# A fourth shared group ahead of the experts in a routed mixture of experts, with x's rows added by VectorE

**Profiler page.** The page is one execution under the profiler, slowest core; times in us unless marked ns, Lnnn a source line. Parts: engine busy times, 40 slices in busy tenths (PEclk is TensorE's granted clock), DMA queues, the critical chain, the costliest instruction groups (busy, mean ns, idle before and its releaser), DMA issues.

```text
span 605.2 us, 9649 instructions
## 1 busy us (share of the span) xinstructions
PE 573.5 (95%) x2594; PEld 280.5 (46%) x2594; DVE 412.2 (68%) x899; ACT 317.7 (53%) x607; POOL 194.1 (32%) x259
## 2 busy tenths in 40 slices
PE   5999999968799998999998999999999999999997
PEld 1224746526344443344443444444445556564646
DVE  2588779887576666576665766676526969696755
ACT  2647985655476766576675666666532222222220
POOL 0000000024332322222343543452108868585400
PEclk9999999989899999999999999999999999999999
DMA  8959986662999999999999999999648696969531
GB/s 285 401 180 368 318 287 230 202 223 71 207 222 225 289 227 228 238 228 288 230 239 224 256 256 263 253 235 246 184 153 287 202 348 196 342 188 345 148 121 70
DMA packets 175681, 143.76 MB, mean 238 GB/s; under 512 B 119888, under 2 KB 136272, under 8 KB 175632
## 3 DMA queue, kind: packets, MB, share of 16 engines
q1 hardware_dynamic: 164832, 107.75, 66.9%
q0 software_dynamic: 10800, 35.40, 21.4%
HBM read 88.19 MB, written 27.00 MB: 190 GB/s over the span
## 4 chain that ended last, share of the span: by engine, by line
PE 49%; DMA 12%; SPq 12%; DVE 11%; ACT 8%; issue 5%; POOL 1%; DVEq 0%; ACTq 0%; POOLq 0%
PE bank L1162 19%; PE bank L1179 11%; PE bank L1226 10%; PE bank L1240 6%; SPq L398 5%; SPq L403 4%; DMA htx<-in_xT 4%; PE bank L1141 4%; DMA htx<-in_w_up 2%; ACT wexp L592 2%; DMA area<-gs_t 2%; SPq L391 2%; DMA htx<-xrow 1%; DMA area<-in_x,idx_e 1%; DVE htx L1034 1%
## 5 line engine op out<-in xcount | busy, mean ns | idle before, releaser
L1240 PE MATMUL bank<-wexp,area 128*128 x426 | 103.3, 379 | 7.4 <-DMA area<-gs_t 7.1
L1162 PE MATMUL bank<-htx,swgu 128*128 128x512 f16 x480 | 104.6, 379 | 0.0
L1226 PE MATMUL bank<-wexp,xb 128*128 x432 | 99.2, 379 | 2.6 <-DMA xb<-xb 2.1
L1226 PE MATMUL bank<-wexp,htx 128*128 x420 | 97.8, 384 | 3.1 <-DMA htx<-xrow 2.8
L512 POOL DMA_INDIRECT area<-in_x,idx_e x71 | 70.8, 997 | 11.3 <-POOL idx_e L508 9.3
L551 POOL DMA_INDIRECT wexp<-slot_rows,idx_c x64 | 68.3, 1066 | 15.3 <-issue 10.8
L1162 PEld LDWEIGHTS bank<-htx,swgu 128*128 128x128 f16 x480 | 46.7, 98 | 56.7 <-issue 1.0
L1162 PE MATMUL bank<-xb,swgu 128*128 128x512 f16 x288 | 64.4, 385 | 5.7 <-DVE gs_t L969 5.4
L1240 PEld LDWEIGHTS bank<-wexp,area 128*128 128x128 f16 x426 | 40.7, 98 | 60.5 <-issue 14.2
L508 POOL COPY idx_e<-slot_tok 128x1 int32<-128x1 int32 x71 | 19.6, 277 | 149.5 <-DVE xb L981 58.1
L1226 PEld LDWEIGHTS bank<-wexp,xb 128*128 128x128 f16 x432 | 41.6, 98 | 55.4 <-issue 7.2
(11 more groups left out here) (158 smaller groups left out, 705.9 us busy)
## 6 DMA issues: line engine op xcount, KB each, us to landing
slot_rows<-area SPq DMA_DIRECT2D x71, 256.0 KB
htx<-in_xT SPq DMA_DIRECT2D x6, 1024.0 KB, 8.6
area<-in_x SPq DMA_DIRECT2D x20, 256.0 KB, 6.1
out_dram<-area SPq DMA_DIRECT2D x20, 256.0 KB, 4.6
wexp<-in_w_gate SPq DMA_DIRECT2D x9, 512.0 KB, 4.8
wexp<-in_w_up SPq DMA_DIRECT2D x9, 512.0 KB, 6.0
area<-in_w_down SPq DMA_DIRECT2D x9, 512.0 KB, 5.8
wexp<-in_xT SPq DMA_DIRECT2D x4, 1024.0 KB, 13.9
```

Source lines behind the costliest of these rows:

```text
L1162: last = mm(ps[b][:, :], swgu[:, which, wp, k, m * P:(m + 1) * P], xhl[:, xp, k, :], start=n == 0, stop=n == 3 * KH - 1)
L1226: last = mm(ps_gu[b][:, :], xts[b][:, xp * KH + k, :], w, start=n == 0, stop=n == 3 * KH - 1)
L1240: last = mm(ps_y[b][:, :], hts[:, b, hp * KM + m, :], w, start=n == 0, stop=n == 3 * KM - 1)
```

**Old kernel.**

| what | value |
|---|---|
| time, median of three runs | 608.78 us (600.93 to 609.71) |
| profiled execution | 606.98 us, span 605.2 us |
| TensorE matmuls, busy | 573.5 us (95%) |
| VectorE, busy | 412.2 us (68%) |
| ScalarE, busy | 317.7 us (53%) |
| GpSimd, busy | 194.1 us (32%) |
| moved by DMA | 143.76 MB, mean 238 GB/s |

**Task.**

```python
logits = (x @ wt.T + repeat(g @ wg.T)) / 2
topk_w, topk_idx = top_k(softmax(logits), 2)
topk_w = topk_w / topk_w.sum(-1, keepdims=True)
gp = leaky(einsum('th,ehm->etm', x, w_gate))      # slope 0.01, E 8, M 256
up = einsum('th,ehm->etm', x, w_up)
y_all = einsum('etm,emh->eth', gp * up, w_down)
y = (y_all of the two chosen * topk_w).sum
p = leaky(x @ sw_gate) * (x @ sw_up) @ sw_down    # 512 wide
out = x + y + p
```

**Modification.** EARLY goes from 3 to 4, while `acc` keeps three homes of rows (HOMES): the rows of group 0 are written to the output once they are ready, group 3 takes their home, and in the last late group the rows of group 0 are read back and combined. x's rows are loaded into a home ahead of its group's down product, and VectorE adds the product from PSUM to them; ScalarE's copies and GpSimd's additions are gone. All four late groups combine eight tiles of rows. The orders in which weights are measured and split are rewritten for sixteen parts in place of twelve, the slot map goes from the middle of the second group's down product to the start of the third group, the homes of the router's x, of two transposed gathers, of the transposed h and of one staged chunk move, and the first loads to be measured no longer wait for the router.

The diff, cut to its core:

```diff
-EARLY = 3
+EARLY = 4
+HOMES = 3
...
-MEASURE_A = [[gu(0)], [], [gu(2)], [gu(3)], [], [gu(7)], [], [], [], [], [], []]
-MEASURE_B = [[dn(0)], [gu(1), dn(1)], [dn(2)], [], [dn(6)], [dn(7)], [], [], [], [], [], []]
-MEASURE_DOWN = [[dn(3), gu(4), dn(4), gu(5), dn(5)], [], []]
-HIGH_A = [[], [SD], [], [], [], [], [dn(0)], [dn(1)], [gu(4)], [], [dn(5)], [dn(6)]]
-HIGH_B = [[], [], [], [], [], [gu(0)], [gu(1)], [gu(2)], [dn(4)], [gu(5)], [gu(6)], []]
-HIGH_DOWN = [[], [dn(2), gu(3), dn(3)], []]
-LOW_A = [[], [SD], [], [], [], [], [], [], [], [], [], []]
-LOW_B = [[], [], [], [], [], [], [gu(0), dn(0)], [gu(1)], [dn(3), gu(4)], [dn(4), gu(5)], [dn(5), gu(6)], [dn(6)]]
-LOW_DOWN = [[], [dn(1), gu(2), dn(2), gu(3)], []]
+MEASURE_A = [[gu(1)], [gu(2)], [gu(3)], [gu(4)], [gu(6)], [gu(7)]] + [[]] * 10
+MEASURE_B = [[dn(1)], [dn(2)], [dn(3)], [dn(4)], [dn(6)], [dn(7)]] + [[]] * 10
+MEASURE_DOWN = [[gu(5), dn(5)], [], [], []]
+HIGH_A = [[], [SD], [], [], [], [], [dn(0)], [dn(1)], [], [], [], [dn(4)], [], [], [], []]
+HIGH_B = [[], [], [], [], [], [gu(0)], [gu(1)], [gu(2)], [gu(3)], [dn(3)], [gu(4)], [gu(5)], [dn(5), gu(6)], [dn(6)], [], []]
+HIGH_DOWN = [[], [dn(2)], [], []]
+LOW_A = [[], [SD]] + [[]] * 14
+LOW_B = [[], [], [], [], [], [], [], [gu(0), dn(0)], [dn(1), gu(2)], [dn(2), gu(3)], [dn(3), gu(4)], [dn(4), gu(5)],
+         [dn(5), gu(6)], [dn(6)], [], []]
+LOW_DOWN = [[], [gu(1)], [], []]
...
         xts = [home.bitcast(F16).rearrange("p (k t) -> p k t", k=2 * KH)
-               for home in (xb[:, 1024:1536], xb[:, 1536:2048], htx[:, 3072:3584], htx[:, 3584:4096])]
+               for home in (xb[:, 1024:1536], xb[:, 1536:2048], area1[:, 1024:1536], area1[:, 1536:2048])]
-        hts = area1[:, 1024:2048].bitcast(F16).rearrange("p (b k t) -> p b k t", b=U, k=2 * KM)
+        hts = htx[:, 3072:4096].bitcast(F16).rearrange("p (b k t) -> p b k t", b=U, k=2 * KM)
...
@@ SyncE
             def load_to_measure(n):
-                if n == gu(0):
-                    sp.wait_ge(lt_mm, NG)
-                    sp.wait_ge(xsq_act, NG // 2)
-                    sp.wait_ge(xsq_dve, NG // 2)
...
+            def store_rows(g):
+                sp.wait_ge(p_ok, (g + 1) * TPG)
+                sp.dma_start(out[g * GT:(g + 1) * GT, :].rearrange("(t p) h -> p t h", p=P), rows_home(g)).then_inc(spill_out, 16)
+
+            def load_rows(g, staged=None):
+                if staged is not None:
+                    sp.wait_ge(hi_ok, split_count(staged))
+                    sp.wait_ge(lo_ok, split_count(staged))
+                elif g < HOMES:
+                    sp.wait_ge(xhi_ok, EARLY * KH)
+                    sp.wait_ge(xlo_ok, EARLY * KH)
+                else:
+                    sp.wait_ge(spill_out, 16)
+                sp.dma_start(rows_home(g), x[g * GT:(g + 1) * GT, :].rearrange("(t p) h -> p t h", p=P)).then_inc(xr_in[g], 16)
...
             for e in range(NE):
                 load_to_measure(gu(e))
                 load_to_measure(dn(e))
+                if e == 1:
+                    load_rows(0, SG)
                 if e == 2:
                     load_x(1)
             for n in (gu(0), dn(0), gu(1), dn(1)):
                 load_chunk(n)
             load_x(2)
             for n in range(gu(2), gu(LAST_E)):
+                if n == gu(3):
+                    store_rows(0)
+                    load_rows(1, gu(0))
+                    load_x(3)
+                if n == gu(5):
+                    load_rows(2)
                 load_chunk(n)
+            load_rows(3)
...
-            late(EARLY, first=True, first_old=0, q0=0)
-            for g in range(EARLY + 1, EARLY + WIDE):
-                late(g, first_old=g * TPG - TPG * EARLY, q0=g * YW - YW * EARLY)
-            late(NG - 2)
-            late(NG - 1, last=True)
+            for g in range(EARLY, NG):
+                late(g, (g - EARLY + 1) % EARLY, (g - EARLY) * YW, first=g == EARLY, last=g == NG - 1)
@@ GpSimd
-            def add_x(t):
-                pool.wait_ge(xr_in, 16 * (t + 1))
-                nc.gpsimd.tensor_tensor(acc[:, t, :], acc[:, t, :], x_piece, ALU.add).then_inc(x_added, 1)
@@ ScalarE
-            def rows_out(g):
-                if g == 1:
-                    act.wait_ge(lo_ok, split_count(gu(0)))
-                if g == 2:
-                    act.wait_ge(lo_ok, split_count(gu(5)))
-                for t in range(TPG):
-                    act.wait_ge(p_mm, g * TPG + t + 1)
-                    A(acc[:, g * TPG + t, :], ps_p[t][:, :], C).then_inc(p_ok, 1)
@@ VectorE
+            def rows_out(g):
+                dve.wait_ge(xr_in[g], 16)
+                for t in range(TPG):
+                    add_p(rows_home(g)[:, t, :], g, t)
...
                     if s == KS:
+                        rows_out(0)
+                    if s == KS + 1:
                         hot_tiles(0)
-                    if s == KS + 1:
+                    if s == KS + 2:
                         hot_tiles(1)
+                    if s == KS + 3:
                         hot_rows(0)
                         hot_rows(1)
+                    if s == 2 * KS:
+                        rows_out(1)
...
+                    if s == 3 * KS - 1:
+                        tile_hots()
+                    if s == 3 * KS + 1:
+                        rows_out(2)
+                    if s == 3 * KS + 2:
+                        tile_scales(1)
+                        tile_scales(0)
...
             x_low_e(2, 2)
             x_low_e(3, 3)
+            rows_out(EARLY - 1)
@@ TensorE
                 for m in range(KS):
-                    if m == KS - 1 and early(g) and g == 1:
-                        slot_map()
...
                     s = g * KS + m
+                    if s == 2 * KS:
+                        slot_map()
```

More of the change, by code:

```diff
@@ L52 @@
 FIRST_SUM = dn(5) + 1
-MEASURE_A = [[gu(0)], [], [gu(2)], [gu(3)], [], [gu(7)], [], [], [], [], [], []]
-MEASURE_B = [[dn(0)], [gu(1), dn(1)], [dn(2)], [], [dn(6)], [dn(7)], [], [], [], [], [], []]
-MEASURE_DOWN = [[dn(3), gu(4), dn(4), gu(5), dn(5)], [], []]
-HIGH_A = [[], [SD], [], [], [], [], [dn(0)], [dn(1)], [gu(4)], [], [dn(5)], [dn(6)]]
-HIGH_B = [[], [], [], [], [], [gu(0)], [gu(1)], [gu(2)], [dn(4)], [gu(5)], [gu(6)], []]
-HIGH_DOWN = [[], [dn(2), gu(3), dn(3)], []]
-LOW_A = [[], [SD], [], [], [], [], [], [], [], [], [], []]
-LOW_B = [[], [], [], [], [], [], [gu(0), dn(0)], [gu(1)], [dn(3), gu(4)], [dn(4), gu(5)], [dn(5), gu(6)], [dn(6)]]
-LOW_DOWN = [[], [dn(1), gu(2), dn(2), gu(3)], []]
+MEASURE_A = [[gu(1)], [gu(2)], [gu(3)], [gu(4)], [gu(6)], [gu(7)]] + [[]] * 10
[8 more added lines that the diff above has]
+LOW_DOWN = [[], [gu(1)], [], []]
 BEHIND_MEASURED = {gu(0): gu(5), dn(0): dn(5), gu(1): gu(7), dn(1): dn(7)}
-BEHIND_SPLIT = {dn(2): dn(0), gu(3): gu(1), dn(3): dn(1), gu(4): gu(2), dn(4): dn(2), dn(5): dn(3), gu(6): gu(4),
-                dn(6): dn(4)}
+BEHIND_SPLIT = {dn(2): dn(0), gu(3): gu(1), dn(3): dn(1), gu(4): gu(2), dn(4): dn(2), gu(5): gu(3), dn(5): dn(3),
+                gu(6): gu(4), dn(6): dn(4)}
 LAST_E = NE - 1
@@ L98, in sems @@
             return [sem(f"{name}{i}") for i in range(n)]
-        WIDE = EARLY
         AHEAD = U - 1
@@ L104, in moe_kernel @@
         R = 3
-        LAST_AT, LOAD_STEP, SPLIT_LAG, ADD_LAG = 1, 3, 2, 8
+        LAST_AT, LOAD_STEP, SPLIT_LAG = 1, 3, 2
         X_AT = LAST_AT + LOAD_STEP * PIECES
-        ROWS_AT = X_AT + LOAD_STEP * KH
+        X_END = X_AT + LOAD_STEP * KH
         assert U == KH
@@ L160, in moe_kernel @@
         X = CHUNKS
-        acc = sb("acc", [P, EARLY * TPG, H])
-        xa = acc[:, (EARLY - 1) * TPG:EARLY * TPG, :]
+        acc = sb("acc", [P, HOMES * TPG, H])
+        xa = acc[:, (HOMES - 1) * TPG:HOMES * TPG, :]
         xb = sb("xb", [P, KH * GT])
@@ L179, in moe_kernel @@
         x_piece = htx[:, 2560:3072]
-        xts = [home.bitcast(F16).rearrange("p (k t) -> p k t", k=2 * KH)
-               for home in (xb[:, 1024:1536], xb[:, 1536:2048], htx[:, 3072:3584], htx[:, 3584:4096])]
         area1 = sb("area1", [P, 2048])
@@ L184, in moe_kernel @@
         xg = [area1[:, 0:512], area1[:, 512:1024], area2[:, 1536:2048]]
-        hts = area1[:, 1024:2048].bitcast(F16).rearrange("p (b k t) -> p b k t", b=U, k=2 * KM)
+        xts = [home.bitcast(F16).rearrange("p (k t) -> p k t", k=2 * KH)
+               for home in (xb[:, 1024:1536], xb[:, 1536:2048], area1[:, 1024:1536], area1[:, 1536:2048])]
+        hts = htx[:, 3072:4096].bitcast(F16).rearrange("p (b k t) -> p b k t", b=U, k=2 * KM)
         z = area1[:, :].rearrange("p (b h) -> p b h", b=TPG)
@@ L200, in stage @@
             return {SD: area1[:, :], gu(0): flat(acc[:, TPG:2 * TPG, :]), gu(1): area1[:, :], gu(2): spare, gu(3): area1[:, :],
-                    gu(4): spare, gu(5): flat(xa), gu(6): spare}[n]
+                    gu(4): spare, gu(5): area1[:, :], gu(6): spare}[n]
         def measured(n):
@@ L216, in x_router, with rows_home, old_home @@
         def x_router(g):
```

(95 more changed lines are left out.)

**Forecast.** TensorE was taken to bound the kernel, busy 573.5 of 605.2 us. 608.8 - 12 (handover) + 3 (additions and loads) + 3 (tail) gave about 602, lowered to 601 us for the expert loop; range 592 to 609.

**After the run.** Change in run time: +1.4%.

The changed kernel takes 612.03 us in the median, the kernel before 606.84 us (20 runs of each): a ratio of 1.0137, 95% interval 1.0109 to 1.0165. The ratio leaves out slow runs, those over 1.5% above the fastest of their kernel, so it is not that of the two medians (1.009). By it the change is slower by 1.4%, where 601 us was forecast, 1.3% under the 608.8 us known then.

The account below looks back on a forecast made before the run.

Parts of the forecast that it names:

- 12 us back at the handover: From third early group to experts: a fourth group's 32 us of matmuls hides TensorE's 11.6 us waits and low clock; 12 us gained.
- VectorE's sixteen additions and the loads: 3 us: Around the third group: 16 row additions and four 1 MB transfers ahead of weight chunks stop TensorE a few times; 3 us lost.
- the way to a slower kernel: Groups two to four: loads ahead of chunks starve the splits, TensorE stops 5 to 8 us in each; 614 us, slower 0.08.
- The clock: Just behind the handover's waits the granted clock falls to 0.87; a microsecond or two more, counted in the gain.
- The tail grows by 3 us: After the last matmul: the last group combines eight row tiles, VectorE turns to earlier sums 5 us in; some 3 us lost.
- A little lower for the expert loop without its row loads: Expert loop: without its row loads, the forecast leans from about 602 to 601 us.
- off the path: The 12 GpSimd additions were held not to bear on the time; no gain counted for removing them.

**Why the prediction was wrong.**

**Main cause.** The change puts four 1 MB transfers (two of x rows, one of x for the last early group, one of spilled rows) into SyncE's queue ahead of weight chunks that ScalarE splits between two gates. ScalarE stands 8.2 and 9.4 us for two chunks: half of the one landed 11.0 us after its issue, the other was not issued until a load of rows ahead of it had what it waited for. h is late, TensorE stops 8.8 us in the third and fourth group, and runs at half clock behind the longest stop. With those transfers issued behind the chunks, and VectorE's additions of one group's rows two parts later, the changed kernel took 602.1 us, 0.990 times the time of the kernel before (0.986 to 0.995), instead of 1.014 times, and its early groups 138.2 us instead of 146.7; with the later additions alone it took 614.5 us. So the order of the queue is the loss: without it the change is not slower. The Trainium skill, in "DMA: Bandwidth & Descriptors" (section "Queues, rings and completion order"), says that each DMA engine takes a queue's descriptors in ring order; the trace agrees, with half a chunk landing 11.0 us after its issue behind 3 MB, where the median of such a load was 6.0 us in the kernel before.

**"12 us back at the handover": the step that failed first.** It took TensorE's idle time between the third group and the experts (11.6 us: 5.4 for h, 1.3 before the slot map, 4.9 for the first transposes) as work that one more group of matmuls would cover. TensorE idled 13.1 us in the same part after the change (8.8 for h, 0.6 for its low half, 3.7 for the first transposes). The extra 31.6 us of matmuls did not help, because the stop comes from ScalarE, which stands for a late load that its program puts ahead of the gate, and the loads were made later. The wait before the slot map went and the transposes' fell by 1.2 us, but that for h grew by 3.4. The forecast put the 5.4 us down to VectorE, the last link; further back in the chain, ScalarE stood 5.2 us for a chunk in the kernel before too, ahead of its gate (start, us, instruction, idle before it):

```profile
115.81 3.30 ACT L607 ACTIVATE wexp<-area,scale 128x2048 f16<-128x2048 f32 x2 [5.19 <-DMA area<-in_w_up]
```

Behind that split came VectorE's of the low half and its tile scales, and only then h. Even with the transfers behind the chunks, the early groups took 138.2 us, where those of the kernel before and one more group make 108.8 + 31.6 = 140.4: 2.2 us came back and not 12. That run has a stop of its own, 4.3 us for those later additions; what an order with neither stop gives was not tried.

**"VectorE's sixteen additions and the loads: 3 us": mis-sized, and half of it the wrong mechanism.** With 12 us gained and 3 lost, the early groups should have been 9 us better; they lost 6.3 us net. With the additions cut to an eighth of their columns the time stayed at 1.013 times (1.008 to 1.018) and the waits for h at 9.0 us; by the traces the additions cost 1.6 us at most. The loads ahead of the chunks were rightly named as the way to a slower kernel, at 614 us with stops of 5 to 8 us in each of three groups. That the time came close to it, 612.0 us, is luck: the stops were 6.3 us in one group and 2.5 in another, and the longer tail and the experts' gain stand in the measured sum beside them. Moving the rows of the third group alone took the change from 1.014 to 0.998 times (0.993 to 1.003).

**The clock.** Behind the stop of 6.3 us the granted clock was 0.50 for 4 us, and 24 matmuls took 7.9 instead of 5.3 us. The forecast counted the low clock as won back; it came again with the new stops. The Trainium skill, "TensorE: Matmul & The Clock Gate" (section "What's actually happening"), says that the throttled state is the default and that activity lifts it; the trace agrees, with 0.50 from 132 to 136 us, behind the stop, and 1.00 again from 140 us on.

**"The tail grows by 3 us": the mechanism was right, but a term of it was left out, and the size was off.** It grew by 6.7 us, from 3.4 to 10.1. The forecast had the sums of the group before, which VectorE turns to 5 us into the last group, but not what hangs on them: their store (4.63 us), then the load of x rows into the same place (6.78 us), before anything can be combined. With the early tiles, which did not wait for that load, combined first in the last group, the tail was 6.0 us and the time 1.007 times (1.003 to 1.011).

**"A little lower for the expert loop without its row loads": mis-sized the other way.** It was called 1 us, and the experts took 9.2 us less. The kernel before without its 12 row loads and additions took 0.985 times its time (0.977 to 0.993), and its experts 280.2 us, as after the change (280.5). But 5.5 of the 9.5 us between that trace and the one of the kernel before lie ahead of the first row load, where nothing was taken out. So at most some 4 us go with the loads and additions, and the cause of the rest is open; with one trace of each it can be the scatter of the kernel before, whose runs went from 595.5 to 615.5 us. The forecast called the additions on GpSimd off the path without a reason; SyncE's queue, which issues the transposes that TensorE waits for, does not stand in its sum.

The late groups lost another 2.0 us, three short stops for VectorE (0.46, 0.33 and 0.60 us) among it; no run took that apart.

**What to carry to other kernels.**

A queue of loads is an engine with a program order of its own: before adding a transfer, ask which wait stands ahead of it and which urgent load behind it, and put the load that is needed last, last. Idle time of the main engine is filled by more work only if what it waits for does not move along with that work. A split or a copy that waits for a load does not belong ahead of the short step that feeds the main engine, unless the load is sure to have landed.

**What the runs showed of the hardware.**

SyncE's issue of a transposed h takes about 1.2 us (median of 67 in the kernel before), and an issue of any transpose can take longer: 3.80 us at 230.53, after which TensorE stood 2.0 us for the next transposed h. Of 130 transposes that SyncE issued between 170 and 440 us, 27 took over 1.6 us in the kernel before, and 9 in the run without row loads and GpSimd's additions. Ahead of the first row load at 288.4 us, where both do the same, it was 9 against 7, behind it 18 against 2. What lengthens a single one was not tried.
